# VectorE's long operations with one PSUM operand, the reverse scan by chunk and the zero fill behind the source stage, in a graph network kernel

**Profile.** The page is one execution under the profiler, slowest core; times in us unless marked ns, Lnnn a source line. Parts: engine busy times, 40 slices in busy tenths (PEclk is TensorE's granted clock), DMA queues, the critical chain, the costliest instruction groups (busy, mean ns, idle before and its releaser), DMA issues. The chain is left out here.

```text
span 1525.4 us, 22660 instructions
## 1 busy us (share of the span) xinstructions
PE 1026.7 (67%) x6901; PEld 831.4 (55%) x6901; DVE 1191.0 (78%) x1330; ACT 698.9 (46%) x1629; POOL 1183.1 (78%) x1054
## 2 busy tenths in 40 slices
PE   2766665566011113438999999999997987998930
PEld 2665654344011113436787778877775775777720
DVE  4999995878998889966888888888883776788730
ACT  3888885333154432113555555555542453445400
POOL 4888877868988887777877778787877767777775
PEclk9999998779555556656999999999996898899965
DMA  5888889997811114563565556666664563455300
GB/s 135 273 274 282 280 280 293 311 308 218 345 31 44 44 33 151 173 198 98 200 202 194 184 198 203 193 214 222 223 220 142 185 188 119 142 165 166 107 22 17
DMA packets 147790, 277.49 MB, mean 182 GB/s; under 512 B 51193, under 2 KB 81247, under 8 KB 147615
## 3 DMA queue, kind: packets, MB, share of 16 engines
q1 hardware_dynamic: 113022, 227.04, 45.0%
q0 software_dynamic: 34720, 49.90, 11.5%
HBM read 156.42 MB, written 121.97 MB: 183 GB/s over the span
## 5 line engine op out<-in xcount | busy, mean ns | idle before, releaser
L847 PEld LDWEIGHTS psum<-w_sb,yb 128*128 128x128 f32 x2352 | 286.3, 199 | 86.9 <-issue 85.2
L407 POOL DMA_INDIRECT gb<-in_x_dram,dst_idx x196 | 268.9, 1372 | 61.9 <-issue 61.9
L847 PE MATMUL psum<-w_sb,yb 128*128 128x64 f32 x2352 | 298.9, 282 | 24.1 <-DVE x1b L1429 14.3
L407 POOL DMA_INDIRECT gb<-in_x_dram,src_idx x196 | 233.6, 1192 | 73.3 <-issue 59.4
L433 POOL DMA_INDIRECT agg_tab<-reg_m,put_idx x196 | 225.3, 1149 | 62.5 <-issue 62.5
L407 POOL DMA_INDIRECT gb<-agg_tab,src_idx x196 | 218.5, 1115 | 60.9 <-issue 59.4
L450 POOL DMA_INDIRECT out_dram<-reg_m,put_idx x196 | 207.6, 1059 | 62.2 <-issue 62.2
L1031 ACT ACTIVATE yb<-psum,vecs 128x1024 f32<-128x1024 f32 (+1 forms) x154 | 179.2, 1163 | 135.7 <-PE psum L809 134.8
L712 PE MATMUL psum<-hb 128*128 128x129 f32 x784 | 103.2, 285 | 80.3 <-DVE hb L1159 80.3
L880 PE MATMUL psum<-wa_blk,h1t 128*128 128x128 f32 x980 | 145.0, 279 | 0.0
L712 PEld LDWEIGHTS psum<-hb 128*128 128x128 f32 x784 | 93.8, 195 | 91.9 <-DVE hb L1159 79.9
(11 more groups left out here) (186 smaller groups left out, 2134.6 us busy)
## 6 DMA issues: line engine op xcount, KB each, us to landing
reg_a<-in_x_dram SPq DMA_DIRECT2D x98, 512.0 KB, 5.3
ht_node<-reg_m SPq DMA_DIRECT2D x49, 512.0 KB, 3.1
reg_a<-ht_node SPq DMA_DIRECT2D x49, 512.0 KB
agg_tab<-zeros SPq DMA_DIRECT2D x50, 500.0 KB
out_dram<-reg_a SPq DMA_DIRECT2D x48, 512.0 KB, 3.0
xb<-x_src SPq DMA_DIRECT2D x28, 448.0 KB, 4.0
xb<-x_dst SPq DMA_DIRECT2D x28, 448.0 KB, 3.5
x_src<-gb POOLq DMA_DIRECT2D x14, 448.0 KB
```

The costliest lines, as they stand in the source:

```text
L407: e.indirect_dma_start(gb[c % 2][:, t * D:(t + 1) * D], None, table, bass.IndirectOffsetOnAxis(ap=idx[:, tile_cols(c, t)], axis=0),).then_ ...
L847: mm = e.matmul(w_bank(ch, u)[:, (2 * j + a) * D:(2 * j + a + 1) * D], yb[u][:, (a * 4 + j) * P:(a * 4 + j + 1) * P], w2_sb[:, :], start=T ...
```

**Timings so far.**

| what | us |
|---|---|
| median of 3 runs (1527.04 to 1529.21) | 1527.09 |
| the profiled execution, its own time | 1527.14 |
| its span | 1525.4 |
| busy in the span: TensorE, VectorE, ScalarE, GpSimd | 1026.7, 1191.0, 698.9, 1183.1 |
| first source chunk on VectorE (L1121 on xb) starts | 244.6 |
| reverse scan (L1221) starts | 385.31 |
| GpSimd's last store of x_dst (L414), first put (L433) | 666.44, 667.32 |
| VectorE's last destination sum (L1315) starts | 683.99 |
| one node chunk of the second stage: L1443 starts at 899.88 and again at | 908.87 |
| first two destination results (L1462 on reg_m) | between 1180 and 1200 |
| GpSimd's last store of agg_src (L414) | 1243.94 |
| TensorE busy in 1200 to 1300, 1300 to 1400, 1400 to 1480 | 81.86, 91.50, 56.39 |

**Reference program.**

```python
h = jnp.maximum(_layernorm(x), 0.0)
# layer 1: softmax aggregation over the edges of each destination
msg = relu(h[src] + edge_attr @ W_edge) + 1e-7
exp_s = exp(msg - segment_max(msg, dst)[dst])
alpha = exp_s / (segment_sum(exp_s, dst)[dst] + 1e-16)
out = (segment_sum(msg * alpha, dst) + h) @ W1
out = (out - mean(out, 0)) * rsqrt(var(out, 0) + 1e-5) * gamma + beta   # over all rows
x = x + relu(out) @ W2
h = jnp.maximum(_layernorm(x), 0.0)
# layer 2: src, dst as above; mean over the edges of each destination
neigh = segment_sum(h[src], dst) / max(count, 1)
x = x + relu(concat([h, neigh]) @ W + b)
```

**Patch.** Row statistics, the messages before their ReLU, the exponentials and the reciprocals live in PSUM instead of SBUF, so that most VectorE operations of many columns have one operand there. ScalarE now applies the ReLU to the messages, and MSG_EPS is added where the weighted sum is formed. To make room, `ps_agg`, `ps_w`, the bank of `turn_h`, `ps_exp` and `ps_inv` are single buffers, with waits that match; `ps_msg` has two. The reverse scan goes chunk by chunk, 14 scans. The 50 pieces of the zero fill are all issued behind the first two loads of destination chunks; 28 of them were issued within the source stage.

```diff
@@ -240,8 +240,15 @@
-ps_agg = [ps_z_flat, ps_t_flat]
+ps_agg = ps_t_flat
...
+ps_mean, ps_rstd = ([psum[:, 4, (2 * s + n) * BT:(2 * s + n + 1) * BT] for s in range(2)] for n in range(2))
+ps_mean2, ps_rstd2 = ([psum[:, 0, (2 * s + n) * BT:(2 * s + n + 1) * BT] for s in range(2)] for n in range(2))
+ps_link = psum[:, 4, 256:258]
+ps_msg = [ps_z, psum[:, 5:7, :]]
+ps_msg_flat = [m.rearrange("p a b -> p (a b)") for m in ps_msg]
+ps_exp = ps_msg_flat[0][:, 0:W]
+ps_inv = ps_msg_flat[1][:, 0:W]
@@ -326,9 +333,9 @@
-def spread(ch, row):
-    return st[ch.s][:, row, 0:ch.tiles].unsqueeze(2).to_broadcast([P, ch.tiles, D])
+def across(ch, stats):
+    return stats[ch.s][:, 0:ch.tiles].unsqueeze(2).to_broadcast([P, ch.tiles, D])
@@ -352,7 +359,7 @@
-    return ps_t[0] if u == 1 and ch.part is NODES else ps_w
+    return ps_w
@@ -571,9 +578,6 @@
         ch = at(0)
-        if ch:
-            zero(ch.c * 2)
-            zero(ch.c * 2 + 1)
         if ch and not early(ch):
@@ -592,8 +596,8 @@
-    with e.Fori(0, ZEROS - 2 * EC) as i:
-        zero(i + 2 * EC)
+    with e.Fori(0, ZEROS) as i:
+        zero(i)
@@ -738,15 +742,15 @@
-        wait_past(e, msg_made, ch.c)
+        wait_past(e, msg_made, ch.c - 1)
         for u, (j0, n) in enumerate(quads(ch)):
             e.wait_ge(ea_copied, ch.c * 2 + 2)
-            e.matmul(ps_z[:, u, 0:n * P], we_blk[:, :], ea_t[ch.s][:, j0 * P:(j0 + n) * P],
+            e.matmul(ps_msg[ch.s][:, u, 0:n * P], we_blk[:, :], ea_t[ch.s][:, j0 * P:(j0 + n) * P],
                      start=True, stop=False, skip_group_check=True)
...
             for j in range(j0, j0 + n):
-                mm = e.matmul(ps_z[:, u, (j - j0) * P:(j - j0 + 1) * P], hb[ch.s][:, j, 0:P],
+                mm = e.matmul(ps_msg[ch.s][:, u, (j - j0) * P:(j - j0 + 1) * P], hb[ch.s][:, j, 0:P],
                               ident[:, :], start=False, stop=(j == j0 + n - 1), skip_group_check=True)
@@ -759,24 +763,24 @@
     e.wait_ge(run_made, EC)
-    e.matmul(ps_o[:, 0:1], swap[:, :], reg_m[:, BORDER], start=True, stop=True).then_inc(link_ps, 1)
+    e.matmul(ps_link[:, 0:1], swap[:, :], reg_m[:, BORDER], start=True, stop=True).then_inc(link_ps, 1)
...
         e.wait_ge(e_summed, EC)
-        e.matmul(ps_o[:, 0:1], swap[:, :], reg_m[:, BORDER], start=True, stop=True).then_inc(link_ps, 1)
+        e.matmul(ps_link[:, 0:1], swap[:, :], reg_m[:, BORDER], start=True, stop=True).then_inc(link_ps, 1)
         e.wait_ge(a_summed, EC)
-        e.matmul(ps_o[:, 1:2], swap[:, :], reg_a[:, BORDER], start=True, stop=True).then_inc(link_ps, 1)
+        e.matmul(ps_link[:, 1:2], swap[:, :], reg_a[:, BORDER], start=True, stop=True).then_inc(link_ps, 1)
...
         e.wait_ge(agg_made, ch.c + 1)
-        wait_past(e, agg_rows, ch.c - 1)
+        wait_past(e, agg_rows, ch.c)
         for j in range(EJ):
-            mm = e.transpose(ps_agg[ch.s][:, j * P:(j + 1) * P], agg_t[ch.s][:, j * P:(j + 1) * P],
+            mm = e.transpose(ps_agg[:, j * P:(j + 1) * P], agg_t[ch.s][:, j * P:(j + 1) * P],
                              ident[:, :])
@@ -790,9 +794,9 @@
-        wait_past(e, t_copied, ch.c * 2 + (u - 1))
+        wait_past(e, t_copied, ch.c * 2 + u)
...
-            mm = e.transpose(ps_t[u][:, (j - j0) * P:(j - j0 + 1) * P],
+            mm = e.transpose(ps_t[1][:, (j - j0) * P:(j - j0 + 1) * P],
@@ -841,7 +845,7 @@
         e.wait_ge(y_done, ch.g * 2 + (u + 1))
-        wait_past(e, x1_done, ch.g * 2 + (u if ch.part is SECONDS else u - 1))
+        wait_past(e, x1_done, ch.g * 2 + u)
         for j in range(n):
@@ -961,6 +965,11 @@
+    def messages(ch):
+        e.wait_ge(run_made, ch.c + 1)
+        e.activation(reg_a[:, cols(ch)], ps_msg_flat[ch.s][:, 0:W], ACT.Relu).then_inc(msg_made, 1)
     def first_nodes(at):
@@ -977,24 +986,26 @@
             copy_attrs(at(0))
-    run(e, SOURCES, first_sources, lag=1)
+        if at(-2):
+            messages(at(-2))
+    run(e, SOURCES, first_sources, lag=2)
...
         e.wait_ge(arg_made, ch.c + 1)
-        e.activation(reg_m[:, cols(ch)], reg_m[:, cols(ch)], ACT.Exp).then_inc(exp_made, 1)
+        wait_past(e, a_summed, ch.c)
+        e.activation(ps_exp, reg_m[:, cols(ch)], ACT.Exp).then_inc(exp_made, 1)
...
             e.wait_ge(sums_linked, 2)
-        wait_past(e, newton_b, ch.c - 1)
-        g = xc[ch.s][:, 0:W]
-        e.activation(g, reg_m[:, cols(ch)], ACT.Ln, bias=soft_eps).then_inc(inv_guess, 1)
+        wait_past(e, agg_made, ch.c)
+        e.activation(ps_inv, reg_m[:, cols(ch)], ACT.Ln, bias=soft_eps).then_inc(inv_guess, 1)
         e.wait_ge(inv_guess, ch.c * 2 + 1)
-        e.activation(g, g, ACT.Exp, scale=-1.0).then_inc(inv_guess, 1)
+        e.activation(ps_inv, ps_inv, ACT.Exp, scale=-1.0).then_inc(inv_guess, 1)
@@ -1002,6 +1013,7 @@
+    e.wait_ge(msg_made, EC)
@@ -1021,7 +1033,7 @@
-        e.activation(ht[u][:, 0:n * P], ps_t[u][:, 0:n * P], ACT.Copy).then_inc(t_copied, 1)
+        e.activation(ht[u][:, 0:n * P], ps_t[1][:, 0:n * P], ACT.Copy).then_inc(t_copied, 1)
@@ -1118,12 +1130,12 @@
-        e.tensor_reduce(st[ch.s][:, 0, 0:ch.tiles], tile_rows(x_of(ch), ch), AX.X, ALU.add)\
+        e.tensor_reduce(ps_mean[ch.s][:, 0:ch.tiles], tile_rows(x_of(ch), ch), AX.X, ALU.add)\
...
-        e.scalar_tensor_tensor(out=tile_rows(xc[ch.s], ch), in0=spread(ch, 0), scalar=-1.0 / D,
+        e.scalar_tensor_tensor(out=tile_rows(xc[ch.s], ch), in0=across(ch, ps_mean), scalar=-1.0 / D,
@@ -1135,14 +1147,14 @@
-        e.reciprocal(st[ch.s][:, 3, 0:ch.tiles], st[ch.s][:, 2, 0:ch.tiles]).then_inc(ln_rstd, 1)
+        e.reciprocal(ps_rstd[ch.s][:, 0:ch.tiles], st[ch.s][:, 2, 0:ch.tiles]).then_inc(ln_rstd, 1)
...
-        e.tensor_scalar(st[ch.s][:, 3, :], st[ch.s][:, 3, :], own_rows[:, :], None, ALU.mult)\
+        e.tensor_scalar(ps_rstd[ch.s], st[ch.s][:, 3, :], own_rows[:, :], None, ALU.mult)\
@@ -1157,7 +1169,7 @@
-                               in1=spread(ch, 3), op0=ALU.max, op1=ALU.mult).then_inc(ln_h, 1)
+                               in1=across(ch, ps_rstd), op0=ALU.max, op1=ALU.mult).then_inc(ln_h, 1)
@@ -1180,18 +1192,15 @@
-    def messages(ch, first):
+    def running_max(ch, first):
         e.wait_ge(h_used[ch.s], ch.w + 1)
-        e.tensor_scalar(reg_a[:, cols(ch)], ps_z_flat[:, 0:W], 0.0, MSG_EPS, ALU.max, ALU.add)\
-            .then_inc(msg_made, 1)
-        e.wait_ge(msg_made, ch.c + 1)
         if first:
...
             e.wait_ge(run_made, ch.c)
-        e.tensor_tensor_scan(reg_m[:, cols(ch)], same[:, cols(ch)], reg_a[:, cols(ch)],
+        e.tensor_tensor_scan(reg_m[:, cols(ch)], same[:, cols(ch)], ps_msg_flat[ch.s][:, 0:W],
                              0.0 if first else before_col(reg_m, ch), ALU.mult, ALU.max)\
@@ -1202,7 +1211,7 @@
         if old:
-            messages(old, first=at(-3) is None)
+            running_max(old, first=at(-3) is None)
         if ago:
@@ -1215,49 +1224,56 @@
     e.wait_ge(border_set, 2)
-    e.tensor_tensor(edge_max, ps_o[:, 0:1], link_both, ALU.mult).then_inc(max_linked, 1)
+    e.tensor_tensor(edge_max, ps_link[:, 0:1], link_both, ALU.mult).then_inc(max_linked, 1)
     e.wait_ge(run_made, EC)
     e.wait_ge(max_linked, 1)
-    e.tensor_tensor_scan(reg_m[:, ::-1], same[:, 1:HALF + 1][:, ::-1], reg_m[:, ::-1], edge_max,
-                         ALU.mult, ALU.max).then_inc(max_made, 1)
-    e.wait_ge(max_made, 1)
+    for c in reversed(range(EC)):
+        m = reg_m[:, c * W:(c + 1) * W][:, ::-1]
+        wait_past(e, max_made, EC - 1 - c)
+        e.tensor_tensor_scan(m, same[:, c * W + 1:(c + 1) * W + 1][:, ::-1], m,
+                             edge_max if c == EC - 1 else reg_m[:, (c + 1) * W:(c + 1) * W + 1],
+                             ALU.mult, ALU.max).then_inc(max_made, 1)
+    e.wait_ge(max_made, EC)
...
         m, a = reg_m[:, cols(ch)], reg_a[:, cols(ch)]
+        e.wait_ge(msg_made, ch.c + 1)
         e.tensor_tensor(m, a, m, ALU.subtract).then_inc(arg_made, 1)
...
         e.wait_ge(exp_made, ch.c + 1)
-        e.tensor_tensor(a, a, m, ALU.mult).then_inc(weighted, 1)
         if not first:
             e.wait_ge(e_summed, ch.c)
-        e.tensor_tensor_scan(m, keep, m, 0.0 if first else before_col(reg_m, ch), ALU.mult, ALU.add)\
+        e.tensor_tensor_scan(m, keep, ps_exp, 0.0 if first else before_col(reg_m, ch), ALU.mult, ALU.add)\
             .then_inc(e_summed, 1)
+        e.wait_ge(e_summed, ch.c + 1)
+        e.scalar_tensor_tensor(out=ps_exp, in0=a, scalar=MSG_EPS, in1=ps_exp, op0=ALU.add, op1=ALU.mult)\
+            .then_inc(weighted, 1)
         e.wait_ge(weighted, ch.c + 1)
...
             e.wait_ge(a_summed, ch.c)
-        e.tensor_tensor_scan(a, keep, a, 0.0 if first else before_col(reg_a, ch), ALU.mult, ALU.add)\
+        e.tensor_tensor_scan(a, keep, ps_exp, 0.0 if first else before_col(reg_a, ch), ALU.mult, ALU.add)\
             .then_inc(a_summed, 1)
...
             for n, region in enumerate((reg_m, reg_a)):
```

(18 more changed lines are left out.)

**Predicted.** GpSimd's indirect DMA issues were taken to bound the kernel at both ends. Writes following the first destination chunk near 1152 us, plus fourteen chunk pairs of about 18.8 us (263 us), gave 1415 us, range 1385 to 1452.

**Outcome.** Faster: a run takes 4.1% less time than it did.

| | before | after |
|---|---|---|
| median, us (4 runs each) | 1527.07 (1525.50 to 1529.21) | 1461.02 (1458.91 to 1466.56) |
| ratio, 95% interval | | 0.9587, 0.9560 to 0.9613 |
| span of the profiled execution | 1525.4 | 1460.7 |
| busy: TensorE, VectorE, ScalarE, GpSimd | 1026.7, 1191.0, 698.9, 1183.1 | 1019.9, 1181.7, 708.0, 994.0 |
| reverse scan starts | 385.31 | 356.21 |

What follows compares the result with a forecast made beforehand.

Steps and rivals of the forecast that it cites:

- a VectorE operation with two SBUF tensors holds GpSimd's issues: Throughout: a VectorE operation with two SBUF tensors shuts GpSimd out (26.24 us issue); one with one does not (0.97 us).
- The other view that was named ahead: Rival: VectorE's busy time holds issues whatever its operands; the 200 us stay, PSUM buffers stall: 1545 us, slower 0.03.
- about 200 us of issues would go: GpSimd's five sets of 196 issues, at 0.97 us each, about 200 us shorter together, not all on the path.
- The start of the node stage: After the front: the node stage starts about 38 us earlier through fewer VectorE waits and operations, less some 12 us.
- 22.9 us of VectorE's waits for gathered source rows: Source stage: the zero fill leaves it, and most of the 22.9 us there goes.
- 15.2 us of message operations: Ahead of the node stage: the messages leave VectorE, saving 15.2 us.
- gave back 13 us, as counted (12): Ahead of the node stage: chunk borders in the reverse scan and single buffers give back some 12 us.
- waits for gathered destination rows (12.1 were counted): Ahead of the node stage: gathers of x_dst arriving earlier end VectorE's 12.1 us of waits.
- One bank for both halves of w costs it next to nothing: Node stage: holding both halves of w in one bank was claimed to cost next to nothing.
- 263 us from the first destination result to the end: Last stage: fourteen pairs of a source and a destination chunk at about 18.8 us each, 263 us in all.
- some 260 us of TensorE's busy time in this stage: Last stage: basis given for the 18.8 us per pair, beside 14 issues of 1.27 us, 17.8 us.
- the starting point: Last stage: writes follow the first destination chunk, taken as near 1190 us before and 1152 after.

**Why the prediction was right in its mechanism and wrong in its size.**

**The cause.** The kernel had two chains side by side. GpSimd ran 784 indirect DMA issues in four sets of 196 (gathers of x for sources and for destinations, puts of the aggregates, gathers of the aggregates) and then the writes, and VectorE with TensorE made the rows to be written. Before, GpSimd's chain was the later one: its last store of gathered aggregates started at 1243.9 us, the first destination result at 1194.0 us, and its writes waited for no result of VectorE. The change cut GpSimd's four sets from 946 to 768 us, so that the store starts at 1063 us; now GpSimd waits for the first destination result, and the end comes 293 us behind that result, which starts at 1167.7 us. The 66 us are what lies between the two bounds, the old one by GpSimd and the new one by VectorE and TensorE. An estimate from these figures: with GpSimd released and VectorE as before the span would be 1194.0 + 293 = 1487 us. So 38 of the 65 us by which the span fell are GpSimd's release, and the other 26 us are the earlier first result. Both parts were needed. With only VectorE's front shortened (zero fill moved, messages on ScalarE) the kernel took 1505.1 us, the fall of its span equals the 24 us by which GpSimd became earlier, and its writes still waited for no result of VectorE. With only the row statistics in PSUM, which frees GpSimd and leaves VectorE nearly as late as before (first destination result at 1185.9 us), it took 1481.4 us.

**That a VectorE operation with two SBUF tensors holds GpSimd's issues, and one with one does not, was right.** Issues beside nothing but operations with one SBUF tensor take 0.94 us (the gathers of x for the sources fell from 1192 to 946 ns on average). With the statistics back in SBUF an issue that began 0.43 us after the start of a normalising operation, which reads two SBUF tensors in that kernel, took 1.61 us, and the gathers of x for the sources 1136 ns. The other view that was named ahead, that an issue is held by VectorE's busy time whatever the operands, does not fit: VectorE was busy for 1181.7 us after and 1191.0 before, while GpSimd's busy time fell by 189 us. The Trainium skill has a rule that fits on its page "SBUF — State Buffer", section "SBUF: two separate sides": the port pair that VectorE and GpSimd share is an exclusive lock, held for the whole instruction, against a VectorE operation with two SBUF inputs when GpSimd's reads SBUF. By that rule the loser blocks fully and does not slow down in part; the trace agrees, with 26.24 us for an issue beside a scan of 26.35 us, and 2.24 us beside a scan of 2.08 us. Every issue here has an index tile in SBUF (src_idx, dst_idx or put_idx) among its inputs.

**That about 200 us of issues would go, and not all on the path, was right** (189 us of GpSimd's busy time went). How much of it was surplus was not worked out: GpSimd now stands for 107.9 us in front of its first write, and with all four row statistics back in SBUF the kernel takes 1460.9 us, the same as with them in PSUM. The other parts (one SBUF tensor for the scans, exponentials and reciprocals, and the reverse scan by chunk) already make GpSimd early enough, though only just: its last store of aggregates then starts at 1163.1 us, the first destination result at 1166.3 us.

**The start of the node stage, forecast 38 us earlier, came 22 us earlier: the first step that missed.** The reverse scan starts 29.1 us earlier where 38 were counted (22.9 us of VectorE's waits for gathered source rows and 15.2 us of message operations). 20.5 and 15.2 us did go, but VectorE then waits 9.7 us in place of 6.7 for TensorE's products and 5.2 in place of 4.1 for the first square, and the first source chunk starts 2.2 us later (246.8 for 244.6 us). The reverse scan and the soft-max gave back 13 us, as counted (12), and the destination stage took 14 us less, 10 of them waits for gathered destination rows (12.1 were counted). At the last destination sum 30.1 us are left, and at the first node result 22.2.

**"One bank for both halves of w costs it next to nothing" was wrong: it costs 7 us.** At the start of the node stage VectorE is held by the DMA of the bias and the operations on it. TensorE stood 6.07 us until VectorE had read the bank, and its clock stayed at the lower level for longer. With the second layer's part undone, double bank included, the piece from the last destination sum to the first node result took 35.7 us in place of 42.9, and the kernel 1456.4 us. All four kernels with the single bank have 42.3 to 43.1 us there, wherever the statistics lie, and all four with two banks 35.0 to 36.3 us. What the single bank of the transposes costs in the last stage was not tried alone.

**The largest miss is the end: 263 us from the first destination result to the end were 293.** The sum multiplied 14 pairs of a source and a destination chunk by 18.8 us, and two of its parts were too small. Between 14 first results lie 13 steps, and they took 20.2 us each (from 1167.7 to 1430.5 us), 1.4 us more than forecast: 18 us in all. The 18.8 us rested on some 260 us of TensorE's busy time in this stage and left its waits out. From the first result on TensorE was busy for less, about 239 us before (1190 to 1480 us); now it is busy for 233.0 of the 262.8 us, which is 17.9 us a step and leaves 2.3 us of waits. Behind the last chunk's first result come its 14 issues and the end of the last one's transfer, 30.2 us, where the sum's fourteenth step left 18.8 us: 11 us. The last issue alone starts 12.1 us before the end of the span (12.2 before), and the sum had no term for it. That 13 real steps took as long as 14 forecast ones is chance. With the first destination result 15.7 us later than forecast (1167.7 for 1152) and these 30 us the miss is 45.7 us, which is all of it (1460.7 for 1415). Of the 15.7 us 4.0 are the starting point, which was read as 1190 us and is 1194.0; the first destination result is 26.3 us earlier where 38 were forecast.

**The zero fill** was counted rightly as VectorE's wait for gathered source rows: with 28 of its pieces put back into the source stage that wait is 31.4 us in place of 2.4, and the changed kernel takes 1483.8 us, 23 us more (17.3 us between the traced executions). The same move in the kernel before makes no difference that can be measured (ratio 0.9990, 0.9967 to 1.0014): VectorE then waits 23.1 us for gathered destination rows, and the end is set by GpSimd.

**What to carry to other kernels.**

Where two engines run long chains side by side, write down when each one hands over its result, and forecast the later of the two; what the earlier chain gains beyond the other is slack, and a saving on it shows only once the later one has been brought below it. Where GpSimd issues many indirect DMAs, look at what VectorE reads meanwhile: moving some of the long operations with two SBUF tensors to one PSUM operand may be enough, and banks taken beyond that can cost more than they bring. A pipeline of n chunks has n - 1 steps from its first result to its last; a step is longer than the busy time of its busiest engine by that engine's waits, and the tail has to be added as a term of its own, from the trace of before.

**What the runs showed of the hardware that was not expected.**

A pause of TensorE went with a later rise of its clock. In the kernel before, the granted clock was 0.50 (the lower level, 1.2 GHz) from 690 to 710 us, when the node stage began, behind a soft-max stage in which TensorE was busy for 24 of 162 us and a destination stage with 49 of 117 us. The product of 2.08 us then took 1.13 us from 716.60 us on, 24 us behind the first one at 692.44. In the full change, with the single bank of w and the 6.07 us pause, the first one was at 662.36; it still took 2.08 us at 692.63, and the first quick one (another product, 1.90 us in place of 3.67) was at 696.56, 34 us behind. The rows of the stretches in the full change, and below them those with the double bank (stretch, length, busy time of TensorE, granted clock, DMA share, GB/s):

```profile
665.00:675.00 10.00, 5.05 (x19) 0.50 0.18 54
675.00:685.00 10.00, 8.88 (x36) 0.50 0.36 109
685.00:695.00 10.00, 10.00 (x35) 0.50 0.14 44
695.00:705.00 10.00, 10.00 (x71) 0.93 0.34 99
```

```profile
665.00:675.00 10.00, 10.00 (x37) 0.50 0.25 73
675.00:685.00 10.00, 10.00 (x38) 0.52 0.30 110
685.00:695.00 10.00, 10.00 (x75) 1.00 0.36 109
```

The other traces show the same pair: in all four kernels with a pause of 6.1 to 6.5 us the first quick product came later behind the first product of the stage (32 to 35 us) than in the four without one or with one of 0.5 us (24 to 26 us). A pause without the single bank was not tried, so the rows only show the two together.

VectorE paid almost nothing for the PSUM operand: the normalising operation took 1173 ns on average with its statistic in PSUM and 1179 ns with it in SBUF, and the reciprocals 244 to 247 ns in place of 238 to 239.
